# A five-layer gated graph network: the weight products moved ahead of the first gather, and the candidate's input part accumulated in PSUM

## The chip, the cores and the metric

One Trainium2 chip (trn2). The program runs on 8 NeuronCores at once, each on its own four of the 32 graphs, and the cores exchange nothing. The metric is the device time in microseconds (us) of the slowest core, median of several executions.

## What is computed

For each graph of 256 nodes with 128 features, `x` is normalized and rectified to `h`, then goes through five layers of a gated recurrent unit over the graph; the result is added to `x`, normalized and rectified again, and goes through one normalized graph convolution:

```
h = relu(layernorm(x));  A = (adj != 0)
for l in 0..4:
    m   = h @ weight[l];          agg = A^T @ m
    r   = sigmoid(agg @ Wir + h @ Whr + b);   z = sigmoid(agg @ Wiz + h @ Whz + b)
    n   = tanh(agg @ Win + b_in + r * (h @ Whn + b_hn))
    h   = (1 - z) * n + z * h
x = x + h * mask
h = relu(layernorm(x));  x = x + D^-1/2 adj D^-1/2 (h @ W) + bias
```

## The kernel before

A unit k (0 to 19) is one layer of one graph: layer k // 4, graph k % 4. The four graphs of a layer are independent; unit k + 4 needs the new h of unit k. All work is done transposed, features on the partitions, in tiles of 128 partitions by 256 nodes. A product keeps nearly the accuracy of float32 by splitting each factor into a high and a low part (`_hi`, `_lo`, type float32r) and adding three products: hi by hi, lo by hi, hi by lo.

The kernel doesn't multiply h by weight[l] and then by the input weights of the gates. It joins the two once per layer: u[l] = weight[l] times the input weights, 128 by 384 (`unite` and `unite_split`, lines 204 to 221). `unite(0)` and `unite(1)` are one float32 matmul each (two rows of the trace); layers 2 to 4 use three split matmuls, for which ScalarE and GpSimd first split the weights (`w_high`, `w_low`). ScalarE then copies the high part out of PSUM (`u_high`, line 445) and VectorE the low part (`u_low`, line 602).

Each unit is made of these pieces:

- `flip(k)` (TensorE, line 240): h transposed into `ps_t`; `t_high` (ScalarE) and `t_low` (VectorE) split it.
- `gather_hi(k)`, `gather_lo(k)` (lines 257, 267): the sum over neighbours; `p_high`, `p_low` split it.
- `r_h`, `z_h`, `hn` (lines 285 to 287): the recurrent part of the three gates, three matmuls each, with the split recurrent weights `v_hi`, `v_lo`.
- `r_hi` and `r_lo`, `z_p`, `new_p` (lines 296 to 301): the input part of the three gates, three matmuls each with u[l].
- `reset_gate`, `update_gate` (ScalarE sigmoids), `reset_h(k)` (VectorE, line 630: rhn = r * (hn + b)), `add_in(k)` (VectorE, line 637: input part of the candidate plus rhn, in `ps_in`), `candidate(k)` (ScalarE tanh), `new_part`, `new_h` (VectorE) and `old_part` (GpSimd: z * h).

In layer 0 `h` comes from the normalization: `stats1`, `moments1`, `add_eps` on VectorE, `root1` on GpSimd (line 778), then `norm1` on VectorE for graphs 0 and 1 (line 583) and on ScalarE for graphs 2 and 3. `edges(c)` (line 589) turns the adjacency into 0 and 1, `v_high` (ScalarE, line 436) and `v_low` (GpSimd, line 810) split the recurrent weights. After unit 19 come `flip_end`, the second normalization and the convolution; the last graph's is cut in halves (`last_new_part`, `last_x2` and so on) to shorten the end.

Every engine runs its own list of these pieces, written out by hand in a fixed order, and waits at semaphores; nothing is reordered at run time. All loads are issued by SyncE in the order of lines 164 to 179: `xs` are the four graphs, `wr` the recurrent weights with the biases, `wf` the input weights with weight[0], `wm` weight[1] to weight[4], `adjs` the adjacencies. Before its first real work TensorE runs `warm_up` matmuls on a constant.

Of the kernel before, what the change touches and what calls it, by code (L numbers as in the profile page):

```python
# [5 lines left out]
P = 128  # L6


def build(nc, x, adj, adj_t, w_first, w_recur, w_rest, w_tail, out, L):
# [24 lines left out]
    with ctx:  # L34
# [118 lines left out]
        def _(sp):  # L153
# [19 lines left out]
            sp.dma_start(wm[:], w_rest).then_inc(in_rest, 16)  # L173
# [17 lines left out]
        def _(pe):  # L191
# [6 lines left out]
            def keep_up(count):  # L198

                pe.wait_ge(rhn_done, UNITS)  # L200
                for _ in range(count):
                    nc.tensor.matmul(ps_hn[:, 0:P], warm[:], warm[:], start=True, stop=True)

            def unite(l):
# [18 lines left out]
            def flip(k):  # L223
# [678 lines left out]
```

## Time and profile before

| | us |
|---|---|
| median of 3 runs | 81.85 (81.81 to 82.48) |
| span of the profiled execution, slowest core (6) | 80.2 |
| span of the other cores | 79.1 to 79.8 |
| TensorE / VectorE / ScalarE / GpSimd busy in the span | 74.6 / 62.8 / 58.5 / 45.4 |

The profile shows one execution. Its own time outside the program's span isn't recorded with it; the median stands 1.65 us above its span, and that is taken as what lies around the span. A row of a timeline gives start and duration in us, the engine, the line, the operation, and output <- inputs. Matmuls overlap, so the step from one start to the next is what a matmul costs TensorE, not its duration.

### The profile page before, as it was taken

The page shows a single profiled execution, that of the slowest core. Times are in us where ns is not written, and L with a number is a line of the kernel's source. Part 1 is how long each engine was busy: PE and PEld are TensorE (multiplying, and loading weights), DVE is VectorE, ACT ScalarE, POOL GpSimd, SP SyncE. Part 2 cuts the span into 40 slices and gives each one's busy share as a digit, 9 for nine tenths or more (in the row PEclk, how much of TensorE's full clock was granted, in tenths as well). Part 3 has the DMA queues.
Part 4 walks back from the last instruction along what each step waited for, and adds up shares of the span by engine and source line. Part 5 has one row for each costly group of instructions (what it writes and reads, how often), then busy time and mean ns, then how long its engine had stood idle before and what let it go on. Part 6 is the DMA issues. An engine that isn't in the chain of part 4 may idle for free.

```text
span 80.2 us, 1916 instructions; the slowest of 8 cores (79.1 to 80.2 us)
## 1 busy us (share of the span) xinstructions
PE 74.6 (93%) x573; PEld 71.1 (89%) x573; DVE 62.8 (78%) x202; ACT 58.5 (73%) x165; POOL 45.4 (57%) x73
## 2 busy tenths in 40 slices
PE   4979799999999999999999999999999999999940
PEld 4969569989999999999999999999999999877720
DVE  0469789798798987799767879698879999997550
ACT  6123598979999996599867899897979456688410
POOL 4056267467994738146330666469673088785930
PEclk9999999999999999999999999999999999999997
DMA  0969999400000000000000000000000000000053
GB/s 23 198 154 282 306 301 353 152 12 0 0 4 0 0 0 12 0 0 0 0 0 8 0 0 0 0 4 0 0 8 0 0 0 0 0 8 0 0 179 82
DMA packets 2889, 4.19 MB, mean 52 GB/s; under 512 B 320, under 2 KB 1600, under 8 KB 2880
## 3 DMA queue, kind: packets, MB, share of 16 engines
q1 hardware_dynamic: 2736, 3.94, 17.0%
q10 hardware_dynamic: 144, 0.13, 0.5%
q8 instruction: 5, 0.08, 0.4%
q14 instruction: 4, 0.03, 0.1%
HBM read 3.55 MB, written 0.52 MB: 51 GB/s over the span
## 4 chain that ended last, share of the span: by engine, by line
PE 75%; DVE 9%; DMA 7%; issue 3%; SPq 2%; DVEq 0%
DMA adjs<-adj 7%; PE ps_p L257 6%; PE ps_p L267 5%; PE ps_t L240 5%; PE ps_p L363 4%; PE ps_in L296 3%; PE ps_in L301 3%; PE ps_in L297 3%; PE ps_hn L286 2%; PE ps_z L297 2%; PE ps_z L296 2%; PE ps_r L285 2%; PE ps_hn L285 2%; PE ps_r L297 2%; PE ps_r L296 2%
## 5 line engine op out<-in xcount | busy, mean ns | idle before, releaser
L833 POOL TENSOR_TENSOR zh<-z_g,h 128x256 f32<-128x256 f32 x20 | 14.9, 746 | 15.3 <-ACT z_g L487 15.2
L826 POOL TENSOR_TENSOR h_lo<-h,h_hi 128x256 fp32r<-128x256 f32 x16 | 11.7, 739 | 6.6 <-ACT h_hi L475 6.6
L630 DVE SCALAR_TENSOR_TENSOR rhn<-ps_hn,wr,r_g 128x256 f32<-128x256 f32 x20 | 9.5, 477 | 2.6 <-ACT r_g L481 1.8
L487 ACT ACTIVATE z_g<-ps_z,b_rz 128x256 f32<-128x256 f32 x19 | 9.0, 472 | 3.1 <-PE ps_z L301 2.7
L492 ACT ACTIVATE ps_in<-ps_in,wr 128x256 f32<-128x256 f32 x20 | 8.9, 446 | 2.1 <-DVE ps_in L637 1.9
L481 ACT ACTIVATE r_g<-ps_r,b_rz 128x256 f32<-128x256 f32 x19 | 9.0, 473 | 1.8 <-PE ps_r L301 1.8
L637 DVE TENSOR_TENSOR ps_in<-ps_in,rhn 128x256 f32<-128x256 f32 x20 | 8.6, 428 | 1.4 <-PE ps_in L301 0.8
L643 DVE SCALAR_TENSOR_TENSOR ps_in<-z_g,ps_in 128x256 f32<-128x256 f32 x19 | 8.1, 425 | 1.8 <-ACT ps_in L492 1.4
L471 ACT ACTIVATE p_hi<-ps_p 128x256 fp32r<-128x256 f32 x20 | 7.7, 383 | 1.6 <-PE ps_p L267 1.5
L257 PE MATMUL ps_p<-edge,n_hi 128*128 128x256 f32 x40 | 8.2, 287 | 0.6 <-DVE edge L589 0.4
L623 DVE TENSOR_TENSOR p_lo<-ps_p,p_hi 128x256 fp32r<-128x256 f32 x20 | 8.3, 415 | 0.4 <-ACT p_hi L471 0.3
L267 PE MATMUL ps_p<-edge,n_lo 128*128 128x256 f32 x40 | 8.2, 287 | 0.0
L649 DVE TENSOR_TENSOR h<-zh,ps_in 128x256 f32<-128x256 f32 x19 | 7.8, 412 | 0.5 <-POOL zh L833 0.3
L240 PE MATMUL ps_t<-ident,h 128*128 128x128 f32 x40 | 7.7, 273 | 0.5 <-DVE h L583 0.5
L617 DVE TENSOR_TENSOR n_lo<-ps_t,n_hi 128x256 fp32r<-128x256 f32 x16 | 6.7, 418 | 0.8 <-ACT n_hi L467 0.7
L475 ACT ACTIVATE h_hi<-h 128x256 fp32r<-128x256 f32 x16 | 6.7, 418 | 0.4 <-DVE h L649 0.2
L257 PEld LDWEIGHTS ps_p<-edge,n_hi 128*128 128x128 f32 x40 | 6.1, 189 | 1.0 <-issue 1.0
L467 ACT ACTIVATE n_hi<-ps_t 128x256 fp32r<-128x256 f32 x16 | 6.1, 384 | 0.8 <-PE ps_t L240 0.7
L296 PE MATMUL ps_in<-p_hi,u_hi 128*128 128x256 f32 x21 | 6.3, 298 | 0.1
L196 PE MATMUL ps_p<-warm 128*128 128x128 f32 x30 | 5.2, 344 | 1.1 <-DVE warm L737 1.1
L267 PEld LDWEIGHTS ps_p<-edge,n_lo 128*128 128x128 f32 x40 | 6.2, 189 | 0.0
L285 PE MATMUL ps_r<-h_hi,v_hi 128*128 128x256 f32 x19 | 6.1, 323 | 0.0
(158 smaller groups left out, 258.6 us busy)
## 6 DMA issues: line engine op xcount, KB each, us to landing
adjs<-adj SPq DMA_DIRECT2D x4, 256.0 KB, 6.8
adjts<-adj_t SPq DMA_DIRECT2D x4, 256.0 KB, 7.4
xs<-x SPq DMA_DIRECT2D x4, 128.0 KB, 3.8
out<-y SPq DMA_DIRECT2D x3, 128.0 KB, 2.3
wf<-w_first SPq DMA_DIRECT2D x1, 256.0 KB, 6.0
wm<-w_rest SPq DMA_DIRECT2D x1, 256.0 KB, 7.0
wt<-w_tail SPq DMA_DIRECT2D x1, 196.0 KB, 7.3
wr<-w_recur SPq DMA_DIRECT2D x1, 195.0 KB, 2.7
```

Of the source, the lines that this page charges most:

```text
L240: last = nc.tensor.transpose(tile(ps_t, t), tile(src, t), ident[:])
L257: nc.tensor.matmul(p_bank[k][:, 0:N], tile(n_hi[c], i), edge[c][:, i * N:(i + 1) * N], start=(i == 0), stop=False)
L267: last = nc.tensor.matmul(p_bank[k][:, 0:N], tile(n_lo[c], i), edge[c][:, i * N:(i + 1) * N], start=False, stop=(i == K - 1))
L285: nc.tensor.matmul(o[:, 0:N], tile(v_hi, q), h_hi[c][:], start=True, stop=False)
L296: nc.tensor.matmul(o[:, 0:N], tile(u_hi[l], q), p_hi[c][:], start=start, stop=False)
L481: nc.scalar.activation(r_g[graph(k)][:], r_bank[k][:, 0:N], ACT.Sigmoid, bias=b_rz[:, 0:1]).then_inc(r_done, 1)
L487: nc.scalar.activation(z_g[graph(k)][:], z_bank[k][:, 0:N], ACT.Sigmoid, bias=b_rz[:, 1:2]).then_inc(z_done, 1)
L492: nc.scalar.activation(a, a, ACT.Tanh, bias=b_ih[:, 2:3]).then_inc(n_done, 1)
L630: nc.vector.scalar_tensor_tensor(rhn[c][:], ps_hn[:, 0:N], b_hh[:, 2:3], r_g[c][:], ALU.add, ALU.mult).then_inc(rhn_done, 1)
L637: nc.vector.tensor_tensor(a, a, rhn[graph(k)][:], ALU.add).then_inc(cand_done, 1)
L826: nc.gpsimd.tensor_tensor(h_lo[c][:], h[c][:], h_hi[c][:].bitcast(F32), ALU.subtract).then_inc(h_lo_done, 1)
L833: nc.gpsimd.tensor_tensor(zh[c][:], z_g[c][:], h[c][:], ALU.mult).then_inc(zh_done, 1)
```

## The change

- **Loads.** `wf` and `wm` are loaded second and third, behind graph 0's x and ahead of `wr`; `adjs[0]` goes ahead of `xs[2]`.
- **Weight products.** All five u[l] are plain float32 matmuls ahead of the first gather, behind ten warm-up matmuls (the five that followed `flip(0)` are dropped). `unite_split`, `w_high` and `w_low` go. u[0] is split by ScalarE and VectorE as before; u[1] to u[4] are copied out of PSUM by ScalarE (`copy_u`) and split later by GpSimd (`u_high`, a cast, and `u_low`). `unite(4)` waits until `copy_u(1)` has emptied its bank.
- **Candidate.** `hn(k)` writes to one of three banks `ps_c`; `reset_h(k)` writes r * (hn + b) back in place; `new_p(k)` waits for it and accumulates the input part on top. `add_in` goes. `hn(k)` waits for the new h of unit k - 3 (banks come round).
- **Order.** The lists of all five engines are written anew. Four of the places: `r_h(0)` and `z_h(0)` move behind the first gather; on VectorE `stats1(1)` and what follows it move behind `u_low0`, `t_low(0)` and `first_n_lo(0)`; `new_p(k)` moves back in TensorE's list; in the end `hn(19)` moves behind `r_lo(19)`.

The diff, cut to its core:

```diff
             load_x(0)
+            sp.dma_start(wf[:], w_first).then_inc(in_first, 16)
+            sp.dma_start(wm[:], w_rest).then_inc(in_rest, 16)
             sp.dma_start(wr[:], w_recur).then_inc(in_recur, 16)
             load_x(1)
+            load_adj(0)
             load_x(2)
-            load_adj(0)
-            sp.dma_start(wf[:], w_first).then_inc(in_first, 16)
             load_adj(1)
             load_x(3)
             load_adj(2)
-            sp.dma_start(wm[:], w_rest).then_inc(in_rest, 16)
             load_adj(3)
...
-                    pe.wait_ge(t_lo, unite_after[l] + 1)
+                if l == 4:
+                    pe.wait_ge(u_copied, 1)
                 nc.tensor.matmul(u_bank[l][:, 0:W3], w, w_ih_t, start=True, stop=True).then_inc(u_ready, 1)
-            def unite_split(l):
...
-                nc.tensor.matmul(o, wm_hi[:, w], wi_hi[:], start=True, stop=False)
-                nc.tensor.matmul(o, wm_lo[:, w], wi_hi[:], start=False, stop=False)
-                nc.tensor.matmul(o, wm_hi[:, w], wi_lo[:], start=False, stop=True).then_inc(u_ready, 1)
...
             def hn(k):
                 h_split(k)
-                if k:
-                    pe.wait_ge(rhn_done, k)
-                gate_h(ps_hn, 2, k, True).then_inc(hn_ready, 1)
+                if k == 1:
+                    pe.wait_ge(u_copied, 2)
+                if k == 2:
+                    pe.wait_ge(r_done, 2)
+                if k >= 3:
+                    pe.wait_ge(h_done, k - 2)
+                gate_h(c_bank[k], 2, k, True).then_inc(hn_ready, 1)
...
             def new_p(k):
-                if k == 1:
-                    pe.wait_ge(r_done, 1)
-                if k >= 2:
-                    pe.wait_ge(h_done, k - 1)
-                gate_p_hi(ps_in[k % 2], 2, k, True)
-                gate_p_lo(ps_in[k % 2], 2, k).then_inc(in_ready, 1)
+
+                pe.wait_ge(rhn_done, k + 1)
+                gate_p_hi(c_bank[k], 2, k, False, True)
+                gate_p_lo(c_bank[k], 2, k, True).then_inc(in_ready, 1)
...
-                nc.vector.scalar_tensor_tensor(rhn[c][:], ps_hn[:, 0:N], b_hh[:, 2:3], r_g[c][:], ALU.add,
-                                               ALU.mult).then_inc(rhn_done, 1)
-
-            def add_in(k):
-                a = ps_in[k % 2][:, 0:N]
-                dve.wait_ge(in_ready, k + 1)
-                dve.wait_ge(rhn_done, k + 1)
-                nc.vector.tensor_tensor(a, a, rhn[graph(k)][:], ALU.add).then_inc(cand_done, 1)
+                a = c_bank[k][:, 0:N]
+                nc.vector.scalar_tensor_tensor(a, a, b_hh[:, 2:3], r_g[c][:], ALU.add, ALU.mult).then_inc(rhn_done, 1)
...
+            def copy_u(l):
                 act.wait_ge(u_ready, l + 1)
+                nc.scalar.activation(u_raw[l][:], u_bank[l][:, 0:W3], ACT.Copy).then_inc(u_copied, 1)
...
+            def u_high(l):
+                pool.wait_ge(u_copied, l)
+                nc.gpsimd.tensor_copy(u_hi[l][:], u_raw[l][:]).then_inc(u_hi_by_pool, 1)
+
+            def u_low(l):
+                pool.wait_ge(u_hi_by_pool, l)
+                nc.gpsimd.tensor_tensor(u_lo[l][:], u_raw[l][:], u_hi[l][:].bitcast(F32), ALU.subtract).then_inc(
+                    u_lo_by_pool, 1)
...
-            warm_up(10); flip(0); warm_up(5); r_h(0); hn(0); z_h(0); flip(1); gather_hi(0)
+            warm_up(10); unite(0); flip(0); unite(1); unite(2); unite(3); unite(4); hn(0)
...
-            root1(0); v_low(); root1(1); root1(2); shift1_of(2); w_low(0); root1(3); shift1_of(3)
+            root1(0); v_low(); root1(1); u_high(1); root1(2); shift1_of(2); join_h(0); root1(3)
```

TensorE at the start of its list, before (`h00` and `h01` are the normalized h of graphs 0 and 1, so the two lines 240 are `flip(0)` and `flip(1)`; 285 to 287 are gate parts of unit 0; line 211 is `unite(0)`):

```order
L196 MATMUL ps_p0<-warm 128x128 x10
L240 MATMUL ps_t<-ident,h00 128x128 x2
L196 MATMUL ps_p0<-warm 128x128 x5
...
L285 MATMUL ps_z<-h_hi0,v_hi 128x256
L286 MATMUL ps_z<-h_hi0,v_lo 128x256
L287 MATMUL ps_z<-h_lo0,v_hi 128x256
L240 MATMUL ps_t<-ident,h01 128x128 x2
L257 MATMUL ps_p0<-edge0,n_hi0 128x256 x2
L267 MATMUL ps_p0<-edge0,n_lo0 128x256 x2
L211 MATMUL ps_in0<-wf 128x384
```

and now (the numbers of the lines are those of the changed kernel: 211 the products, 228 flips, 247 and 257 the gather, 275 to 277 gate parts):

```order
L195 MATMUL ps_p0<-warm 128x128 x10
L211 MATMUL ps_p0<-wf 128x384
L228 MATMUL ps_t<-ident,h00 128x128 x2
L211 MATMUL ps_p1<-wf,wm 128x384
...
L277 MATMUL ps_c0<-h_lo0,v_hi 128x256
L247 MATMUL ps_p0<-edge0,n_hi0 128x256 x2
L257 MATMUL ps_p0<-edge0,n_lo0 128x256 x2
...
L277 MATMUL ps_z<-h_lo0,v_hi 128x256
L228 MATMUL ps_t<-ident,h01 128x128 x2
L275 MATMUL ps_r<-h_hi0,v_hi 128x256
```

The five products stand ahead of the first gather, `flip(1)` behind it, and `r_h(0)` behind `flip(1)`, where it was ahead of both.

GpSimd at the start of its list, before (`inv1_1` is `root1(1)`, whose result `norm1(1)` on VectorE waits for):

```order
L778 TENSOR_TENSOR inv1_0<-ve1_0,minus_half 128x2
L810 TENSOR_TENSOR v_lo<-wr,v_hi 128x384
L778 TENSOR_TENSOR inv1_1<-ve1_1,minus_half 128x2
L778 TENSOR_TENSOR inv1_2<-ve1_2,minus_half 128x2
L783 TENSOR_TENSOR shift1_2<-minus_mean1_2,inv1_2 128x2
```

and now:

```order
L765 TENSOR_TENSOR inv1_0<-ve1_0,minus_half 128x2
L797 TENSOR_TENSOR v_lo<-wr,v_hi 128x384
L765 TENSOR_TENSOR inv1_1<-ve1_1,minus_half 128x2
L801 CAST u_hi1<-u_raw1 128x384
L765 TENSOR_TENSOR inv1_2<-ve1_2,minus_half 128x2
```

`root1(1)` still stands behind `v_low`, and the cast of u[1] now directly behind `root1(1)`.

VectorE around unit 19, before (`rhn3` is `reset_h(19)`, the line 637 `add_in(19)`, 655 `last_new_part(0)`; `x2_2`, `st2_2` and `mv2_2` are the second normalization of graph 2):

```order
L649 TENSOR_TENSOR h2<-zh2,ps_in0 128x256
L690 BN_AGGR mv2_1<-st2_1 128x2 x2
L630 SCALAR_TENSOR_TENSOR rhn3<-ps_hn,wr,r_g3 128x256
L695 SCALAR_TENSOR_TENSOR ve2_1<-mv2_1,ve_d 128x2
L700 TENSOR_SCALAR minus_mean2_1<-mv2_1 128x2
L667 SCALAR_TENSOR_TENSOR x2_2<-ps_in0,wt,xs2 128x128 x2
L637 TENSOR_TENSOR ps_in1<-ps_in1,rhn3 128x256
L681 BN_STATS st2_2<-x2_2 128x6 x2
L690 BN_AGGR mv2_2<-st2_2 128x2 x2
L655 SCALAR_TENSOR_TENSOR ps_in1<-z_g3,ps_in1 128x128
```

and now:

```order
L640 TENSOR_TENSOR h2<-zh2,ps_c0 128x256
L628 SCALAR_TENSOR_TENSOR ps_c1<-ps_c1,wr,r_g3 128x256
L686 SCALAR_TENSOR_TENSOR ve2_1<-mv2_1,ve_d 128x2
L658 SCALAR_TENSOR_TENSOR x2_2<-ps_c2,wt,xs2 128x128 x2
L672 BN_STATS st2_2<-x2_2 128x6 x2
L691 TENSOR_SCALAR minus_mean2_1<-mv2_1 128x2
L681 BN_AGGR mv2_2<-st2_2 128x2 x2
L646 SCALAR_TENSOR_TENSOR ps_c1<-z_g3,ps_c1 128x128
```

The addition is gone; between it and the tanh stand now the three matmuls of `new_p(19)` on TensorE.

## Rows read from the trace of the kernel before

**Rows 1.** TensorE's waits behind the first, that for the warm-up's constant: total, times, longest

```profile
PE ps_t L240 <- DVE h L583: 0.5, 1, 0.5
PE ps_p L257 <- DVE edge L589: 0.4, 1, 0.4
```

**Rows 2.** Busy time of each engine by stretch (us from the span's start), core 6

```profile
core 6: us, PE busy (x) PEld busy (x) DVE busy (x) ACT busy (x) POOL busy (x), PEclk, DMA share, GB/s
...
20.00:60.00 40.00, 40.00 (x336) 40.00 (x335) 33.03 (x88) 34.52 (x102) 24.00 (x33) 1.00 0.01 2
```

**Rows 3.** Timeline of TensorE: first gather, first weight product, and a later wait

```profile
9.05 0.48 PE L257 MATMUL ps_p<-edge,n_hi 128*128 128x256 f32 x2 [0.44 <-DVE edge L589]
...
9.61 0.81 PE L211 MATMUL ps_in<-wf 128*128 128x384 f32 x2
...
10.72 0.28 PE L286 MATMUL ps_p<-h_hi,v_lo 128*128 128x256 f32 x1
10.84 0.28 PE L287 MATMUL ps_p<-h_lo,v_hi 128*128 128x256 f32 x1
11.25 0.48 PE L257 MATMUL ps_p<-edge,n_hi 128*128 128x256 f32 x2
```

**Rows 4.** Chain that ended last: weight products on TensorE, start and step

```profile
9.77 0.64 PE ps_in L211 x2
...
16.71 0.66 PE ps_t L211 x2
...
22.55 0.17 PE ps_t L219
```

**Rows 5.** SyncE's issues, core 6, start and duration

```profile
1.16 0.43 SPq L165 DMA_DIRECT2D wr<-w_recur  x1
...
2.58 0.43 SPq L159 DMA_DIRECT2D adjs<-adj  x1
```

**Rows 6.** Issue to landing of the four adjs, the first the quickest, on cores 6 and 0

```profile
DMA to landing us min/median/max: 5.9/6.8/7.2
...
DMA to landing us min/median/max: 4.7/5.8/6.7
```

**Rows 7.** Timelines of ScalarE, VectorE and GpSimd in the front, core 6

```profile
3.93 0.52 ACT L436 ACTIVATE v_hi<-wr 128x384 fp32r<-128x384 f32 x1 [1.69 <-DMA wr<-w_recur]
...
3.69 0.16 DVE L574 TENSOR_TENSOR ve<-mv,eps 128x2 f32<-128x2 f32 x1
6.07 0.47 DVE L574 TENSOR_TENSOR ve<-mv,eps 128x2 f32<-128x2 f32 x1
7.53 0.58 DVE L583 TENSOR_SCALAR h<-xs,mv,inv 128x128 f32<-128x128 f32 x2
...
5.53 1.00 POOL L810 TENSOR_TENSOR v_lo<-wr,v_hi 128x384 fp32r<-128x384 f32 x1 [0.81 <-DVE h L583]
6.62 0.70 POOL L778 TENSOR_TENSOR inv<-ve,minus_half 128x2 f32<-128x2 f32 x1
```

**Rows 8.** Costliest groups: VectorE's and ScalarE's parts of the candidate's chain

```profile
L630 DVE SCALAR_TENSOR_TENSOR rhn<-ps_hn,wr,r_g 128x256 f32<-128x256 f32 x20 | 9.5, 477 | 2.6 <-ACT r_g L481 1.8 <-PE ps_hn L287 0.8
L481 ACT ACTIVATE r_g<-ps_r,b_rz 128x256 f32<-128x256 f32 x19 | 9.0, 473 | 1.8 <-PE ps_r L301 1.8
L637 DVE TENSOR_TENSOR ps_in<-ps_in,rhn 128x256 f32<-128x256 f32 x20 | 8.6, 428 | 1.4 <-PE ps_in L301 0.8
```

**Rows 9.** Timelines of VectorE and GpSimd in the end, core 6

```profile
68.39 0.45 DVE L630 SCALAR_TENSOR_TENSOR rhn<-ps_hn,wr,r_g 128x256 f32<-128x256 f32 x1
...
70.39 0.29 DVE L655 SCALAR_TENSOR_TENSOR ps_in<-z_g,ps_in 128x128 f32<-128x128 f32 x1
...
74.08 0.74 DVE L712 TENSOR_SCALAR h<-t,inv2d 128x128 f32<-128x128 f32 x1 [0.43 <-POOL inv2d L837]
...
74.02 1.40 POOL L841 TENSOR_TENSOR x<-x,wt 128x256 f32<-128x256 f32 x2
```

More of the change, by code:

```diff
@@ L198, in keep_up @@
             def keep_up(count):
[L200 removed]
+                pe.wait_ge(h_done, UNITS - 1)
                 for _ in range(count):
[L202 removed]
+                    nc.tensor.matmul(ps_c[0][:, 0:P], warm[:], warm[:], start=True, stop=True)
             def unite(l):
@@ L398, in _ @@
             pe.wait_ge(warm_ready, 1)
-            warm_up(10); flip(0); warm_up(5); r_h(0); hn(0); z_h(0); flip(1); gather_hi(0)
-            gather_lo(0); unite(0); r_h(1); z_h(1); gather_hi(1); gather_lo(1); r_hi(0); r_lo(0)
-            flip(2); z_p(0); r_hi(1); new_p(0); gather_hi(2); r_lo(1); z_p(1); hn(1); gather_lo(2)
-            flip(3); new_p(1); r_h(2); r_hi(2); hn(2); unite(1); z_h(2); r_lo(2); z_p(2)
-            gather_hi(3); gather_lo(3); new_p(2); flip(4); r_h(3); r_hi(3); z_h(3); z_p(3)
@@ new lines, in _ @@
+            gather_hi(0); gather_lo(0); z_h(0); flip(1); r_h(0); r_hi(0); z_p(0); gather_hi(1)
+            r_lo(0); gather_lo(1); r_h(1); z_h(1); hn(1); r_hi(1); flip(2); r_lo(1); z_p(1)
+            gather_hi(2); gather_lo(2); new_p(0); hn(2); r_h(2); flip(3); new_p(1); r_hi(2); z_h(2)
+            r_lo(2); z_p(2); gather_hi(3); gather_lo(3); flip(4); r_h(3); hn(3); new_p(2); r_hi(3)
+            r_lo(3); z_h(3); gather_hi(4); flip(5); z_p(3); gather_lo(4); r_h(4); gather_hi(5)
+            flip(6); gather_lo(5); new_p(3); r_hi(4); r_lo(4); z_h(4); z_p(4); gather_hi(6); hn(4)
@@ new lines, in _ @@
+            hn(5); gather_lo(6); r_h(5); r_hi(5); r_lo(5); flip(7); new_p(4); z_h(5); hn(6); z_p(5)
+            new_p(5); r_h(6); r_hi(6); r_lo(6); z_h(6); flip(8); gather_hi(7); z_p(6); gather_lo(7)
+            hn(7); new_p(6); r_h(7); r_hi(7); r_lo(7); gather_hi(8); flip(9); gather_lo(8); z_h(7)
+            z_p(7); r_h(8); r_hi(8); new_p(7); hn(8); gather_hi(9); r_lo(8); gather_lo(9); flip(10)
+            z_h(8); z_p(8); r_h(9); gather_hi(10); new_p(8); flip(11); gather_lo(10); r_hi(9)
+            r_lo(9); z_h(9); hn(9); gather_hi(11); gather_lo(11); z_p(9); new_p(9); flip(12)
@@ new lines, in _ @@
+            r_h(10); r_hi(10); z_h(10); r_lo(10); z_p(10); hn(10); hn(11); gather_hi(12); flip(13)
+            gather_lo(12); r_h(11); r_hi(11); r_lo(11); gather_hi(13); new_p(10); z_h(11); z_p(11)
+            r_h(12); r_hi(12); r_lo(12); gather_lo(13); hn(12); new_p(11); z_h(12); flip(14)
+            r_h(13); new_p(12); z_p(12); r_hi(13); hn(13); gather_hi(14); r_lo(13); flip(15)
+            z_h(13); gather_lo(14); z_p(13); gather_hi(15); r_h(14); r_hi(14); flip(16); r_lo(14)
+            hn(14); gather_lo(15); z_h(14); new_p(13); r_h(15); gather_hi(16); z_p(14)
@@ new lines, in _ @@
+            gather_lo(16); r_hi(15); new_p(14); r_lo(15); flip(17); hn(15); z_h(15); z_p(15); hn(16)
+            r_h(16); gather_hi(17); r_hi(16); r_lo(16); flip(18); new_p(15); z_h(16); gather_lo(17)
+            z_p(16); new_p(16); gather_hi(18); r_h(17); flip(19); r_hi(17); r_lo(17); gather_lo(18)
+            hn(17); z_h(17); z_p(17); flip_end(0); new_p(17); r_h(18); r_hi(18); gather_hi(19)
+            r_lo(18); gather_lo(19); hn(18); z_h(18); flip_end(1); z_p(18); new_p(18); r_h(19)
+            r_hi(19); r_lo(19); hn(19); z_h(19); z_p(19); flip_end(2); new_p(19); conv_g(0)
```

233 lines of the change are left out of this document (102 added, 131 removed).

## The prediction

> **What bounds the kernel now.** I read the waits of each engine first, TensorE's before the others. Behind the one for the warm-up's constant there are two, 0.5 and 0.4 us, and the last ends with the first adjacency [rows 1]. From then on nothing is waited for: the table of stretches shows TensorE busy for 40.0 of the 40 us from 20 to 60, at full granted clock, VectorE for 33.0, ScalarE for 34.5, GpSimd for 24.0 [rows 2]. Busy alone would not prove a bound, so I look at the steps in the timeline: a matmul of 256 columns starts 0.12 us behind the one ahead of it (10.72, 10.84), and a wait shows as a longer step (10.84 to 11.25, so 0.29 lost) [rows 3]. Few such places exist behind 12 us. So from the first gather at 9.05 to about 68 us the kernel takes the time of TensorE's list. What leaves that list is gained, and what delays its start is lost; what leaves VectorE's list gains nothing there by itself. Behind 68 us the end is a chain through several engines.
>
> I count from one place in both kernels: 9.61, where the first weight product starts [rows 3]. By then TensorE has done the first gather, `flip(1)` and all three h parts of unit 0.
>
> **Out of TensorE's list.** `unite(0)` steps 0.64 and `unite(1)` 0.66, and the three split products are nine matmuls of 0.17 [rows 4]: 0.64 + 0.66 + 9 x 0.17 = 2.83. Into it behind the same place comes `r_h(0)`, three steps of 0.12, 0.36 (`z_h(0)` too has moved, but fits into a wait, below). Net 2.47 us less.
>
> **The five products in front.** They cost 5 x 0.65 = 3.2 us, at half the clock 6.5. They run while graph 0's statistics and `v_low` are made, that is until 8.9 (below), from about 5 us on. So they are hidden at the fast level; if TensorE runs at 1.2 GHz all along they end at about 11.5, level with what I find for `flip(1)`, so still nothing. Five warm-up matmuls fewer cost nothing. `copy_u` (four copies on ScalarE, 0.5 each by the copy of `v_hi` [rows 7]) run ahead of the first `p_high`, beside the gather.
>
> **The late weights.** `wr` was issued second and landed 2.7 us later (1.16 to 3.9, where `v_hi` starts) [rows 5, 7]. Now it is fourth, issued at about 2.1, behind 128, 256 and 256 KB; with its own 195 that is 835 KB. Just as many bytes lie before the end of `adjs[0]` in the old order (128 + 195 + 128 + 128 + 256), and that was issued at 2.58 and took 5.9 us on core 6 and 4.7 on core 0 [rows 5, 6]: landed at 8.5 and 7.3. The lower bound is its present 2.7 us: 4.8. I take 7.3, the same bytes on a core where they came faster, since larger rows now stand in front; 4.8 and 8.5 are kept as ends.
>
> From there follow, in a row: `v_high` 0.52 to 7.85; `v_low` 1.00 to 8.9; `root1(1)`, which stands behind it in GpSimd's list, 0.70 [rows 7]. `add_eps(1)` has to be done for it. In the trace that small addition took 0.47 us instead of 0.16, starting at 6.07 within `v_low` (5.53 to 6.53) and ending with it [rows 7]; so I let it end with `v_low` again, at 8.9, and `root1(1)` at 9.75.
>
> Then the new cast of u[1] follows on GpSimd. No row shows a cast there; the nearest is the subtraction of the same 128x384, 1.00 us [rows 7], which I take; 0 and 2.0 are the ends. Does it hold up `norm1(1)` on VectorE, which is released at the same moment? The row of line 712 says so: 74.08 to 74.82 for one half tile, of an operation of the same kind as `norm1`, begun just behind an addition of GpSimd (74.02, two in 1.40) and done as the first of them ends [rows 9]. `norm1(1)`'s two halves took 0.58 [rows 7]. So `norm1(1)` ends at 10.75 + 0.55 = 11.3 instead of 10.35.
>
> The Trainium skill (SBUF — State Buffer, section "Who interferes with whom") has the rule: GpSimd and VectorE share one pair of ports, and whichever starts first holds it for its whole instruction. The rows named above agree with it. By that rule the cast comes first, as it only waits for a copy long done, and speaks against this change; were it not to hold, the time would be that of the first rival.
>
> `flip(1)` can then start at 11.45 and is through at 11.6, with the first gather (adjacency at about 8.6, `edges(0)` behind `add_eps(1)`, gather 9.5 to 10.0) and `z_h(0)` done in the meantime. So the place of 9.61 is reached 2.0 us later, and 2.0 - 2.47 = -0.5.
>
> **Behind it.** The wait of 0.29 for the second adjacency [rows 3] goes, since TensorE now comes there after 12: -0.2, with 0.1 left for others.
>
> **The loop.** `new_p(k)` now waits for `reset_h(k)`: behind it on TensorE stand the next units' parts, so a late one stops everything. From the end of `r_lo(k)` to rhn lie 0.47 (sigmoid) and 0.48 (`reset_h`) [rows 8] and some 0.3 of hand-overs, 1.25 us; in the new list the closest case, units 16 to 18, has about 1.45 us of matmuls in between, the others 1.6 and more. So it holds unless ScalarE or VectorE are an instruction late. VectorE is freer by `add_in`, 8.6 us in all [rows 8]; GpSimd gets seven more operations of about 1 us behind the front and loses one `w_low`, 24 to some 30 of 40 us, and its in-order `h_low` stands in TensorE's way. I take +0.1; the ends are 0 and 2.0 (0.1 for each unit). Returning of the `ps_c` banks costs nothing: `hn(k)` stands behind the `flip` that waits for the same h.
>
> **The end.** Between `reset_h(19)` and the first `last_new_part` lie 2.00 us [rows 9]. `add_in(19)` (0.43 [rows 8]) leaves, three matmuls and their outflow (0.36 + 0.16) come, which is even; but `hn(19)` now stands behind `r_lo(19)`, so the reset gate comes 0.36 earlier, and `conv_x2(2)` no longer stands ahead of the addition. -0.4, ends 0 and -0.6. The rest of the end is as it was.
>
> **Sum** against the execution in the trace: -0.5 - 0.2 + 0.1 - 0.4 = -1.0, so a span of 79.2 for 80.2. The median of the runs, 81.85, lies 1.65 above that span; with the same 1.65 around it: 80.8.
>
> **Rivals.**
> *The front costs less.* The cast doesn't hold `norm1(1)` (-0.95), or `wr` lands near its present 2.7 us. For it: on TensorE's side nothing else waits there; all of the first megabyte may flow faster in larger rows. Against it: row 712. 80.8 - 0.95 = 79.9.
> *The waits of `new_p` eat the gain.* 0.05 us more in each of 20 units is 1.0: 81.8, no change. For it: the margin of 0.2 us in units 16 to 18, and ScalarE's 34.5 of 40. Against it: the freer VectorE.
> *Slower: GpSimd's list ahead of `norm1(1)`.* `v_low`, `root1(1)` and the cast run one behind another on a late `wr`. If it lands at 8.5 as the bytes did on core 6 (+1.2) and the cast takes 2.0 us (+1.0), `flip(1)` starts at 13.65 and the time is 83.0. The change breaks even at `flip(1)` = 12.5 and is slower by 1% from 13.3. For it: the slowest of eight cores counts, and core 6 has the late landing. Against it: other cores' landings.
>
> **How the numbers follow.** A measurement can tell about 1%, 0.8 us, from no change. Forecast 0.45 (own range 80.1 to 81.5; two thirds of it faster by over 1%: 0.30, same 0.15). Front cheaper, 0.22, all faster. `new_p`, 0.17: same 0.13, slower 0.04. Slower, 0.16: slower 0.12, same 0.04. Together faster 0.52, same 0.32, slower 0.16. The range goes from 79.4 (half a us under the first rival; all ends of the front at once would go further) to 82.6, past the no-change case and into the slower one; about 0.1 is left out on each side.
>
> **What would show it.** Right: `flip(1)` at 11 to 12 us with TensorE idle ahead of it for a us or so; the cast at GpSimd directly behind the second `inv` and `norm1(1)` ending half a us behind the cast; then steps of 0.12 with hardly a wait until about 67; the first `last_new_part` near 69.4. Wrong: `norm1(1)` running beside the cast; `wr` landed before 6 or after 8; TensorE waiting for rhn in the loop over 1 us in all; the end no shorter behind `reset_h(19)`.

## The result, and the profile after

The changed kernel takes 87.47 us (87.29 to 87.72, five executions), the kernel before 82.45 (81.81 to 82.48): a ratio of 1.0677, 95% interval 1.0615 to 1.0739. Slower, and above the range. In each of the five executions four of the eight cores ran at a mean granted clock of 0.832 to 0.839 and took 84.7 to 85.9 us, and the other four at 0.994 or more took 78.9 to 80.1; which four changed from one execution to the next. The slowest core is always one of those at the lower clock, so the measured time is theirs.

The view of the cores, profiled execution of the changed kernel (span, mean granted clock):

```profile
core 0: 84.8 us, clock 0.836
...
core 3: 85.5 us, clock 0.835
core 4: 79.5 us, clock 0.997
...
core 6: 79.7 us, clock 1.000
```

Core 6, on which the prediction was worked out, is 0.5 us shorter than before (80.2). What happened on core 0 is in the table of stretches (columns as in [rows 2]):

```profile
9.00:10.00 1.00, 1.00 (x11) 1.00 (x10) 0.80 (x4) 0.55 (x2) 1.00 (x2) 1.00 1.03 314
10.00:11.00 1.00, 0.75 (x7) 0.55 (x6) 1.00 (x7) 0.77 (x3) 0.07 (x1) 0.94 1.18 270
11.00:12.00 1.00, 1.00 (x9) 1.00 (x9) 1.00 (x5) 0.36 (x1) 0.87 (x3) 0.81 0.89 298
20.00:60.00 40.00, 40.00 (x302) 40.00 (x301) 24.56 (x64) 30.38 (x90) 24.85 (x34) 0.81 0.00 1
```

and the same stretch on core 6:

```profile
20.00:60.00 40.00, 40.00 (x337) 39.81 (x336) 27.06 (x71) 32.83 (x100) 26.55 (x37) 1.00 0.01 2
```

The granted clock (third column from the right) leaves 1.00 between 10 and 11 us, is 0.81 from 11 us on and stays there: a value between the two levels of 1.2 and 2.4 GHz. TensorE is busy for all of the 40 us on both cores, but gets through 302 matmuls instead of 337. The steps show it; core 0's timeline of TensorE, from `r_h(0)` to the last `z_p(19)`, with two neighbours in the middle:

```profile
10.74 0.39 PE L275 MATMUL ps_r<-h_hi,v_hi 128*128 128x256 f32 x1
...
40.30 0.30 PE L295 MATMUL ps_r<-p_lo,u_hi 128*128 128x256 f32 x1
40.43 0.30 PE L275 MATMUL ps_z<-h_hi,v_hi 128*128 128x256 f32 x1
...
73.14 0.30 PE L295 MATMUL ps_z<-p_lo,u_hi 128*128 128x256 f32 x1
```

A step is 0.13, where core 6 steps 0.12 as before [rows 3], and the stretch takes 62.4 us (on the other three cores at the lower clock too); on core 6 (11.71 to 68.06) it takes 56.35. That is 11% longer at a clock 19% lower, so the price has to be read from the steps and not from the ratio of the clocks; what makes up the difference no run shows. Busy shares hide all this: a slower matmul is a longer busy time. Before, this stretch was at 1.00 [rows 2].

**The front on core 6** (full clock). TensorE: the warm-up, the first product, `flip(0)`, the last product, the first gather, `flip(1)`, `r_h(0)`:

```profile
1.05 4.64 PE L195 MATMUL ps_p<-warm 128*128 128x128 f32 x20 [1.05 <-DVE warm L728]
5.49 1.54 PE L211 MATMUL ps_p<-wf 128*128 128x384 f32 x2
6.82 0.45 PE L228 MATMUL ps_t<-ident,h 128*128 128x128 f32 x2
...
9.07 0.88 PE L211 MATMUL ps_p<-wf,wm 128*128 128x384 f32 x2
...
10.25 0.40 PE L247 MATMUL ps_p<-edge,n_hi 128*128 128x256 f32 x2
...
11.48 0.41 PE L228 MATMUL ps_t<-ident,h 128*128 128x128 f32 x2 [0.25 <-issue]
11.71 0.36 PE L275 MATMUL ps_r<-h_hi,v_hi 128*128 128x256 f32 x1
```

The other engines there, answering to [rows 7], and the issue and landing of `wf` and `wr` [rows 5, 6]:

```profile
7.06 0.49 ACT L439 ACTIVATE u_hi<-ps_p 128x384 fp32r<-128x384 f32 x1 [4.83 <-PE ps_p L211]
...
8.02 0.52 ACT L435 ACTIVATE v_hi<-wr 128x384 fp32r<-128x384 f32 x1
...
9.53 0.16 DVE L571 TENSOR_TENSOR ve<-mv,eps 128x2 f32<-128x2 f32 x1
...
10.62 0.76 DVE L580 TENSOR_SCALAR h<-xs,mv,inv 128x128 f32<-128x128 f32 x2 [0.20 <-POOL inv L765]
...
8.68 1.00 POOL L797 TENSOR_TENSOR v_lo<-wr,v_hi 128x384 fp32r<-128x384 f32 x1 [3.55 <-ACT v_hi L435]
9.77 0.82 POOL L765 TENSOR_TENSOR inv<-ve,minus_half 128x2 f32<-128x2 f32 x1
10.54 0.50 POOL L801 CAST u_hi<-u_raw 128x384 fp32r<-128x384 f32 x1
...
1.16 0.43 SPq L164 DMA_DIRECT2D wf<-w_first  x1
...
2.10 0.43 SPq L166 DMA_DIRECT2D wr<-w_recur  x1
...
wf<-w_first SPq DMA_DIRECT2D x1, 256.0 KB, 4.2
...
wr<-w_recur SPq DMA_DIRECT2D x1, 195.0 KB, 4.9
```

`flip(1)` starts 0.03 from the predicted 11.45, but by another road. `wr` landed at 2.10 + 4.9 = 7.0; `v_high` started at 8.02 with no wait at all, since it stands in ScalarE's list behind `u_high0`, which waited 4.83 us for the first product. That one starts at 5.49, straight behind the last warm-up matmul and without a wait, as its weights have landed at 5.36 (1.16 + 4.2), and took 1.33 us to the next start where the later products step 0.65. The warm-up too is slow here: 20 rows in the 4.44 us from 1.05 to 5.49, 0.22 each, where core 4 needs 3.68 (1.06 to 4.74); the granted clock is given as 1.00 on both. On core 4 `v_high` does wait for `wr`, by 0.69, and starts at 7.34, as forecast. On core 6 all is later from there by one chain: `v_lo` ends at 9.68 instead of 8.9, `root1(1)` at 10.59 instead of 9.75. The cast then takes 0.50 and not 1.00 and lengthens `norm1(1)` by 0.2 (0.76 for 0.58), and does not hold it by 0.95. Two misses of 0.8 with opposite signs.

**The end on core 6** (answering to [rows 9]): ScalarE's sigmoid and tanh of unit 19, VectorE from a held `negate_mean2` to the first `last_new_part`:

```profile
67.30 0.47 ACT L479 ACTIVATE r_g<-ps_r,b_rz 128x256 f32<-128x256 f32 x1 [0.27 <-PE ps_r L295]
...
69.59 0.45 ACT L490 ACTIVATE ps_c<-ps_c,wr 128x256 f32<-128x256 f32 x1 [0.67 <-PE ps_c L295]
...
66.63 0.68 DVE L691 TENSOR_SCALAR minus_mean<-mv 128x2 f32<-128x2 f32 x1
...
68.10 0.38 DVE L640 TENSOR_TENSOR h<-zh,ps_c 128x256 f32<-128x256 f32 x1
68.40 0.48 DVE L628 SCALAR_TENSOR_TENSOR ps_c<-ps_c,wr,r_g 128x256 f32<-128x256 f32 x1
...
70.00 0.44 DVE L691 TENSOR_SCALAR minus_mean<-mv 128x2 f32<-128x2 f32 x1
...
70.51 0.27 DVE L646 SCALAR_TENSOR_TENSOR ps_c<-z_g,ps_c 128x128 f32<-128x128 f32 x1
```

The reset gate is ready at 67.77, but `reset_h(19)` starts at 68.40, when VectorE's list comes to it; the tanh ends at 70.04 and `last_new_part` starts at 70.51.

So two questions for the runs: what brings the lower clock, and where the 2.5 us taken from TensorE's list went on the cores that kept theirs.

### The profile page after: what moved, and what is told of

It is laid out like the page before. It is cut to its first block, busy times and chain, and to the rows that moved or that the text cites. A ratio compares the mean times of both kernels' runs of the same rounds, so it can differ in the third digit from the quotient of the medians.

```text
span 85.5 us, 1847 instructions; the slowest of 8 cores (79.3 to 85.5 us)
## 1 busy us (share of the span) xinstructions
PE 81.7 (96%) x560; PEld 78.1 (91%) x560; DVE 55.6 (65%) x178; ACT 58.3 (68%) x163; POOL 48.8 (57%) x79
## 4 chain that ended last, share of the span: by engine, by line
PE 96%; DVE 1%; issue 0%
PE ps_p L247 6%; PE ps_t L228 6%; PE ps_p L257 6%; PE ps_p L195 5%; PE ps_p L364 4%; PE ps_c L288 3%; PE ps_c L275 3%; PE ps_c L290 3%; PE ps_c L295 3%; PE ps_c L276 3%; PE ps_c L277 3%; PE ps_r L275 3%; PE ps_z L288 3%; PE ps_z L275 3%; PE ps_z L276 3%; PE ps_r L277 3%
## 5 line engine op out<-in xcount | busy, mean ns | idle before, releaser
L634 DVE SCALAR_TENSOR_TENSOR ps_c<-z_g,ps_c 128x256 f32<-128x256 f32 x19 | 8.1, 426 | 8.1 <-ACT ps_c L490 6.0
L628 DVE SCALAR_TENSOR_TENSOR ps_c<-ps_c,wr,r_g 128x256 f32<-128x256 f32 x20 | 9.8, 489 | 4.8 <-ACT r_g L479 4.0
L490 ACT ACTIVATE ps_c<-ps_c,wr 128x256 f32<-128x256 f32 x20 | 9.0, 449 | 2.1 <-PE ps_c L295 1.7
L257 PE MATMUL ps_p<-edge,n_lo 128*128 128x256 f32 x40 | 9.1, 314 | 0.0
L228 PE MATMUL ps_t<-ident,h 128*128 128x128 f32 x40 | 8.7, 303 | 0.2 <-issue 0.2
L640 DVE TENSOR_TENSOR h<-zh,ps_c 128x256 f32<-128x256 f32 x19 | 7.8, 412 | 0.7 <-POOL zh L823 0.4
L288 PE MATMUL ps_c<-p_hi,u_hi 128*128 128x256 f32 x21 | 7.0, 334 | 0.0
L275 PE MATMUL ps_c<-h_hi,v_hi 128*128 128x256 f32 x21 | 6.5, 312 | 0.0
L295 PE MATMUL ps_c<-p_lo,u_hi 128*128 128x256 f32 x21 | 6.5, 309 | 0.0
L290 PE MATMUL ps_c<-p_hi,u_lo 128*128 128x256 f32 x21 | 6.4, 305 | 0.0
```

Of the source, the lines that this page charges most:

```text
L228: last = nc.tensor.transpose(tile(ps_t, t), tile(src, t), ident[:])
L257: last = nc.tensor.matmul(p_bank[k][:, 0:N], tile(n_lo[c], i), edge[c][:, i * N:(i + 1) * N], start=False, stop=(i == K - 1))
L275: nc.tensor.matmul(o[:, 0:N], tile(v_hi, q), h_hi[c][:], start=True, stop=False)
L288: nc.tensor.matmul(o[:, 0:N], tile(u_hi[l], q), p_hi[c][:], start=start, stop=False, skip_group_check=onto)
L295: return nc.tensor.matmul(o[:, 0:N], tile(u_hi[layer(k)], q), p_lo[graph(k)][:], start=False, stop=True, skip_group_check=onto)
L490: nc.scalar.activation(a, a, ACT.Tanh, bias=b_ih[:, 2:3]).then_inc(n_done, 1)
```

## The experiments

Theory A: the row of float32 products in front brings the lower clock. B: the new loop does. C: the loads do. Runs of one group share a chip and the executions of the kernel before; the five chips are named V to Z. The kernel before was executed 87 times on them, and no core's mean clock was below 0.979 in any.

### Chip V: products taken away, added, or on constants

`e1_no_products`, in TensorE's list (the copies read the input weights):

```diff
-            warm_up(10); unite(0); flip(0); unite(1); unite(2); unite(3); unite(4); hn(0)
+            warm_up(10); unite(0); flip(0); hn(0)
```

> The changed kernel without the weight products of layers 1 to 4 on TensorE; the copies on ScalarE take the input weights instead, so u[1] to u[4] are other numbers of the same kind and size (that part of the computation is left out). All waits behind, the loads, the loop and the end stay. Theory A (the row of float32 products in front brings the lower granted clock): all eight cores stay at 0.99 or above, spans 79 to 81, time 81 to 82.5. Theory B (the loop's denser list or the new order brings it, the front has no part): four cores at about 0.835, spans 85 to 86, time 87 to 88. Theory C (the new order of the loads beside TensorE's work): as B, since the loads are unchanged.

Measured: 84.35 us (83.70 to 88.58, four executions), ratio 1.0235 (1.0102 to 1.0369). Three executions kept 0.958 or more on all cores; in one, cores 0 to 3 fell to 0.84 to 0.86 and it took 88.58. The others are slow for another reason, seen in the stretches of core 2 (9.69 is where `hn(0)` starts after 3.13 us of waiting for `v_lo`):

```profile
8.00:10.00 2.00, 0.31 (x1) 0.34 (x2) 1.71 (x8) 2.00 (x5) 1.35 (x2) 0.73 0.99 313
10.00:13.00 3.00, 3.00 (x15) 3.00 (x15) 2.42 (x11) 1.14 (x4) 1.65 (x4) 0.50 1.04 297
13.00:16.00 3.00, 3.00 (x17) 3.00 (x16) 1.72 (x9) 1.49 (x6) 1.54 (x3) 0.54 0.64 235
20.00:60.00 40.00, 40.00 (x334) 39.62 (x334) 27.67 (x73) 33.31 (x101) 27.27 (x37) 1.00 0.01 2
```

With nothing to do in front TensorE came down to 0.50, the level of 1.2 GHz, just as the loop began. The products also keep the clock up.

`e2_ones`: `matmul(u_bank[l], warm, warm3)` on ones for l = 1 to 4.

> As the kernel without products, but TensorE does four float32 products of the same size on a constant of ones in their place, and nobody reads them (u[1] to u[4] are the input weights again). TensorE is as busy in front as in the changed kernel. Theory A with the data counting: 0.99 or above on all cores, 81 to 82.5. Theory A with only the busy float32 stretch counting: four cores at 0.835, 87 to 88. Theories B and C: four cores at 0.835, 87 to 88.

Measured: 82.08 (81.77 to 82.60, ten executions), 1.0016 (0.9974 to 1.0057); no core below 0.99.

`e3_two`: `unite(3); unite(4)` left out of the list.

> As the kernel without products, but with the products of layers 1 and 2 in front, on the real weights (three products in all with the first; u[1] to u[4] are the input weights). Theory A: less of the stretch, so either 0.99 or above (81 to 82.5) or a lower clock in some executions only; if it is the same 0.835 in every one, three products are enough. Theories B and C: 0.835, 87 to 88.

Measured: 83.41 (82.06 to 84.39, ten), 1.0064 (0.9996 to 1.0132); never near 0.835, but in seven executions one to three cores at 0.979, and such a core mostly took 81 to 83 us instead of 80.

`e4_before_extra`, in the kernel before:

```diff
-            warm_up(10); flip(0); warm_up(5); r_h(0); ...
+            warm_up(10); flip(0); extra(1); extra(2); extra(3); extra(4); r_h(0); ...
```

> The kernel before with the changed kernel's order of the loads and four added float32 products of the weights behind flip(0) in place of the five warm-up matmuls, on real weights, read by nobody; loop and end are those of the kernel before. Theory A: four cores at about 0.835, spans 86 to 88, time 88.5 to 90. Theory B: all cores at 0.99 or above; the products wait for wm at about 6.7 and take 2.7, so the first gate parts start 1 to 2 us later: time 83 to 84.5. Theory C: lower clock as in A.

Measured: 84.53 (84.05 to 84.84, four), 1.0276 (1.0195 to 1.0358), 0.994 or more on all cores. `e2_ones` has the new loop and loads and kept its clock, which speaks against B and C, but only if the changed kernel itself falls on this chip, and that had not been tried.

### Chip W: the changed kernel beside two others

> The changed kernel itself, unchanged, beside the others on their chip. If the lower granted clock belongs to the kernel: four cores at about 0.835, spans 85 to 86, time 87 to 88, in every execution, as in the five shown. If it belongs to a chip or to a moment: all cores at 0.99 or above, spans 79 to 80, time 81 to 82, in most or all executions.

Measured (unchanged kernel): 87.52 (81.94 to 87.94, four). One execution kept full clock on all cores and took 81.94; in the others eight, two and four cores were at 0.83 to 0.84.

`f2_same_copies`: only `copy_u` reads the input weights instead of the bank.

> The changed kernel with all five products on TensorE, but the copies on ScalarE take the input weights, so u[1] to u[4] are other numbers (that part of the computation is left out); it differs from the one with ones only in the operands of four matmuls. Theory A (a row of float32 products on real numbers in front brings the lower clock, and the loop's own numbers have no part): four cores at about 0.835, 87 to 88. If the numbers in layers 1 to 4 decide whether the lower clock is held: it falls at 10 to 12 us, as before, and comes back later, time between 82 and 87. If neither: 0.99 or above, 81.8 to 82.6, as with ones.

Measured: 87.67 (87.60 to 87.72, four), 1.0696 (1.0635 to 1.0757); four to eight cores at 0.83 to 0.84 in all four. So the numbers of layers 1 to 4 are not the cause.

`f3_spread`: ones in front, the real products at four places of the loop, such as

```diff
-r_h(8); r_hi(8); new_p(7)
+r_h(8); r_hi(8); unite(3); new_p(7)
```

> The changed kernel with the products of layers 1 to 4 moved into the loop (each one float32 product of 0.65 in the bank of the flips, its copy and split behind it), and four float32 products on ones, read by nobody, in their old place. All numbers are those of the reference; loop, order and loads are otherwise the changed kernel's. Theory A: no lower clock, spans 82 to 83, time 84 to 85.5 (79.5 to 80.5 of the kernel with ones plus 4 x 0.65 of TensorE's list). Theory B (the loop brings it): four cores at about 0.835, spans 88 to 89, time 90 to 91.

Measured: 86.58 (86.44 to 86.74, four), 1.0571 (1.0509 to 1.0633), 0.995 or more on all cores. The clock is as theory A has it, the time is not: four products cost 4.5 us over the 82.1 of the kernels with ones, not 2.6. TensorE's waits say why (core 6):

```profile
PE ps_t L217 <- DVE n_lo L615: 1.1, 2, 0.8
PE ps_t L236 <- ACT u_raw L445: 0.5, 1, 0.5
```

It waits for the bank of the flips to be read, and again for the copy to empty it.

### Chip X: does it belong to the chip?

> The changed kernel unchanged, as the measure for the three beside it on this chip. Both theories: four or eight cores at about 0.835 in most executions, time 87 to 88; perhaps an execution without, 82.

Measured (unchanged kernel): 82.09 (81.73 to 83.20, ten), 0.9989 (0.9956 to 1.0022); no core below 0.993. On this chip the change makes no difference.

> The kernel with four products on ones once more, now on the same chip and in the same call as the changed kernel (u[1] to u[4] are the input weights). Theory A (the row of float32 products on real numbers brings the lower clock): 0.99 or above on all cores in all executions, 81.7 to 82.6. Rival (the earlier result was the chip's): 0.835 as in the changed kernel, 87 to 88.

Measured (as `e2_ones`): 82.24 (81.84 to 82.65, ten), 1.0009 (0.9980 to 1.0037), 0.99 or more.

> As that kernel, but only the last product is on ones: the first and those of layers 1 to 3 are on the real weights (copies from the input weights again). Theory A with a dose: somewhere between, some executions at 0.835 and some at 1.0, 82 or 87.5. If all are at 1.0, the fifth product is what tips it; if all are at 0.835, four are enough.

Measured (only the product of layer 4 on ones): 82.35 (81.98 to 82.53, ten), 1.0026 (0.9997 to 1.0055), 0.992 or more.

> The kernel before with the changed kernel's loads and five float32 products in front in the changed kernel's places (one ahead of flip(0), four behind it), read by nobody; loop and end are those of before. Theory A in its strong form (the front alone suffices): four cores at 0.835, time 89 to 91. Rival (the front has to meet the changed kernel's first units behind it; with the old ones nothing happens): all at 0.99 or above, 84 to 85, as with the four products.

Measured (`e4_before_extra` with a fifth product ahead of `flip(0)`): 84.85 (84.71 to 85.15, four), 1.0311 (1.0266 to 1.0357), 0.993 or more. Since the changed kernel keeps its clock here too, neither of the last two says anything on what brings the lower one. The chip, or the moment of these runs, has a part in it: each chip was used once, so the two can't be told apart.

### Chip Y: once more, with the products apart, and with other loads

> The changed kernel unchanged, as the measure for the others on this chip. Theory A' (the row of float32 products brings a chip near its limit; whether it goes over depends on the chip): either 0.835 on four or eight cores in most executions and 87 to 88, or 1.0 in nearly all and 81.7 to 82.7, not half of each.

Measured (unchanged kernel): 81.74 (81.55 to 83.29, ten), 0.9971 (0.9935 to 1.0007), full clock.

> Four of the five products on ones (u[1] to u[4] are the input weights). Theory A': 0.99 or above in all executions and 81.8 to 82.6, also where the changed kernel beside it is at 0.835. Rival (chip and moment alone decide, for any kernel with the changed loop): the same clock as the changed kernel beside it.

Measured: 82.07 (81.70 to 82.22, ten), 1.0013 (0.9982 to 1.0044), full clock.

`k3_spaced`: `ones(4)` behind each product.

> The changed kernel with all five real products, and four matmuls on ones, read by nobody, behind each, so that the same products take about twice as long; all numbers are the reference's. At the full clock: front later by 2 to 3.5 us, time 84 to 85.5. Theory A' (the load in a short time counts): full clock also where the changed kernel beside it is at 0.835. Rival (that all five are done in front counts, however far apart): 0.835 there, 89 to 91.

Measured: 85.48 (85.33 to 91.08, five), 1.0416 (1.0331 to 1.0501). Four executions at full clock; in one, cores 4 to 7 were at 0.88 and it took 91.08. So spacing the products is no safeguard, and a chip on which the changed kernel never fell can fall.

`k4_loads`, on the kernel with ones:

```diff
             sp.dma_start(wf[:], w_first).then_inc(in_first, 16)
-            sp.dma_start(wm[:], w_rest).then_inc(in_rest, 16)
             sp.dma_start(wr[:], w_recur).then_inc(in_recur, 16)
             load_x(1)
             load_adj(0)
+            sp.dma_start(wm[:], w_rest).then_inc(in_rest, 16)
```

(the products on ones no longer wait for `wm`).

> The kernel with ones once more, with the weights of layers 1 to 4 (256 KB, which nothing in front then reads) loaded behind the first adjacency instead of third. If the bytes ahead of the recurrent weights and the first adjacency set the start of the loop: 256 KB at the 270 to 300 GB/s of the front are 0.9 us, so flip(1) and the first gather come 0.6 to 1.0 earlier and the time is 81.2 to 81.7 at full clock. If the order of GpSimd's list (the cast ahead of the second normalization) sets it: within 0.2 us of the kernel with ones, 82.0 to 82.4.

Measured: 81.72 (81.31 to 81.99, ten), 0.9952 (0.9917 to 0.9988), 0.35 under the kernel with ones beside it: less than the 0.6 to 1.0 of the bytes. Its slowest core, 7, shows what holds instead (TensorE's first product, then ScalarE):

```profile
5.89 1.63 PE L213 MATMUL ps_p<-wf 128*128 128x384 f32 x2
```

```profile
7.55 0.49 ACT L441 ACTIVATE u_hi<-ps_p 128x384 fp32r<-128x384 f32 x1 [5.32 <-PE ps_p L213]
...
8.51 0.52 ACT L437 ACTIVATE v_hi<-wr 128x384 fp32r<-128x384 f32 x1
```

The first product again starts late and takes 1.42 us to the next start (7.31), and `v_high` comes behind it without waiting for its own data; so on all eight cores of this run, where in `k2_ones` two cores (1 and 5) still wait for `wr`. So neither reason given was the whole: in this trace `v_high` is held by ScalarE's list behind the first product. No run moved `v_high` ahead of `u_high0`, so what that order costs is not shown.

### Chip Z: the end, the wait in front, and the operands

`m1_end`, VectorE's and TensorE's lists:

```diff
-            negate_mean2(0); stats2(1); new_part(18); moments2(1); new_h(18); reset_h(19); scale2(1)
-            conv_x2(2); stats2(2); negate_mean2(1); moments2(2); last_new_part(0); scale2(2)
-            last_new_h(0); last_new_part(1); negate_mean2(2); last_new_h(1); last_x2(0); last_x2(1)
+            negate_mean2(0); new_part(18); new_h(18); reset_h(19); stats2(1); moments2(1); scale2(1)
+            negate_mean2(1); conv_x2(2); last_new_part(0); last_new_part(1); last_new_h(0)
+            last_new_h(1); stats2(2); moments2(2); scale2(2); negate_mean2(2); last_x2(0); last_x2(1)
...
-            keep_up(2); keep_up(1); conv_y(0); flip_last(0); flip_last(1); conv_g(1)
+            keep_up(2); keep_up(1); flip_last(0); flip_last(1); conv_y(0); conv_g(1)
```

> The changed kernel with the end's order altered: on VectorE new_part(18), new_h(18) and reset_h(19) ahead of the statistics of graph 1, and last_new_part and last_new_h ahead of the statistics of graph 2; on TensorE the two flip_last ahead of conv_y(0). Theory E (at full clock the end gave nothing because VectorE's list holds reset_h(19) 0.6 us behind its sigmoid and last_new_part 0.4 behind the tanh): 0.4 to 0.8 less than the changed kernel's 0.997 to 0.999 of the kernel before, so a ratio of 0.989 to 0.994, 81.2 to 81.7. Rival (another chain sets the end): within 0.2 us of the changed kernel, 81.9 to 82.2. Where the chip grants the lower clock, 86.5 to 87.5 instead.

`m3_both`, in addition:

```diff
-            gather_hi(0); gather_lo(0); z_h(0); flip(1); r_h(0); r_hi(0)
+            z_h(0); gather_hi(0); gather_lo(0); r_h(0); flip(1); r_hi(0)
```

> As that, and in front z_h(0) ahead of the first gather and r_h(0) ahead of flip(1), in the time in which TensorE waits there (0.4 us ahead of flip(1), up to 0.9 ahead of the gather on the core where the adjacency lands last). Theory F (this wait is part of what the front cost): another 0.2 to 0.5 less, 80.8 to 81.4, ratio 0.985 to 0.991. Rival (the next piece, r_hi(0), waits for p_hi instead): no more than 0.1 less than with the end alone. At the lower clock 86 to 87.

`m4_both_ones`: that kernel with products 1 to 4 on ones.

> As that, with four of the five products on ones (u[1] to u[4] are the input weights, so that part of the computation is left out). At full clock: the same time as with both orders altered, within 0.4. Theory A': full clock in all executions, also where the two beside it are at 0.835. Rival (chip alone): the clock of the two beside it.

Measured: `m1_end` 89.00 (88.77 to 89.17, eight executions), two to six cores at 0.83 to 0.84 in every one; `m3_both` 88.75 (88.66 to 89.10, eight), 1.0830 (1.0758 to 1.0903), four to eight cores at 0.83 to 0.87 in every one; `m4_both_ones` 83.46 (83.17 to 83.66, six), 1.0173 (1.0130 to 1.0216), no core below 0.994. The stretch from 20 to 60 us on core 4, in `m3_both`:

```profile
20.00:60.00 40.00, 40.00 (x302) 40.00 (x301) 24.57 (x64) 30.87 (x91) 24.34 (x34) 0.81 0.01 1
```

and in `m4_both_ones`:

```profile
20.00:60.00 40.00, 40.00 (x337) 39.79 (x336) 27.05 (x71) 32.83 (x100) 26.42 (x36) 1.00 0.01 2
```

Same chip, lists and loads; what differs is the operands of four products, what the copies read, which `f2_same_copies` cleared, and one thing that was not varied by itself: the kernels with ones fill one more constant first and start the warm-up at 1.46 instead of 1.05. The first products of the two overlap all the same (4.89 to 5.57 in `m3_both`, 5.37 to 5.89 in `m4_both_ones`). Eight of eight against none of six.

Theory E falls: at full clock this end costs 1.3 us (83.46 against 82.1 to 82.2 of the kernels with ones). `m1_end` itself says the same on core 2, at full clock: from the last `z_p` to the start of TensorE's last matmuls it takes 9.94 (67.88 to 77.82), the changed kernel on core 6 8.68 (68.06 to 76.74). `m4_both_ones`, core 6, VectorE, ScalarE and TensorE:

```profile
70.03 0.48 DVE L655 TENSOR_TENSOR h<-zh,ps_c 128x128 f32<-128x128 f32 x2 [0.58 <-POOL zh L828]
```

```profile
72.47 0.88 ACT L504 ACTIVATE h<-x,shift,inv2d 128x128 f32<-128x128 f32 x2 [1.49 <-POOL shift L790]
```

```profile
73.45 1.10 PE L368 MATMUL ps_p<-adjts,h 128*128 128x256 f32 x4 [1.24 <-issue]
```

The last unit's h is hardly earlier: it is complete 3.31 us behind the start of the last `z_p` (67.20 to 70.51), in the changed kernel 3.57 (68.06 to 71.63). VectorE stands ready for it but waits 0.58 for `old_part(19)`, which GpSimd reaches late. And graph 2's statistics, now behind it, make its rectified h late by 1.49 on ScalarE and `conv_g(2)` by 1.24 on TensorE, where it stands ahead of the last graph's convolution. Theory F is not borne out: `m3_both` is 0.25 under `m1_end` at the lower clock, but on cores at full clock the stretch from `flip(1)` to the last `z_p` is 56.5 (`m3_both`, core 0: 11.38 to 67.89) against 56.6 (`m1_end`, core 2: 11.28 to 67.88), although `r_h(0)`, 0.36, has left it (at the lower clock it is 62.3 against 62.65).

No version was found that beats the kernel before; with the real products only the changed kernel itself on chip Y comes near (0.9971, interval touching 1).

## Why the prediction was wrong

**The step that failed** is that the 0.12 us of a matmul, read at a granted clock of 1.00 [rows 2, 3], would hold in the changed kernel. The prediction gave the products in front no price at all, "hidden at the fast level", and had no rival in which work that is hidden in time changes the clock of what follows. On core 0 that stretch alone is 6.05 us longer than on core 6 (62.4 for 56.35), and that is the result: on chip W the same kernel took 81.94 in the one execution that kept its clock and 87.28 to 87.94 in the three that did not.

What brings it: shown is that, on a chip where it happens, making four of the five products on ones instead of weights takes it away (chip Z: 8 of 8 against 0 of 6; chip W, with ones in front: 7 of 8 for the two kernels with real products, 0 of 4). That the later warm-up of the kernels with ones has no part is argued, not shown. On chip Z the loads and the loop behind products on ones don't bring it (`m4_both_ones`), and the fall doesn't need the changed kernel's own numbers in layers 1 to 4 (`f2_same_copies`). Shown too is that the chip, or the moment, decides: on X and Y the changed kernel kept its clock in 20 of 20. Open is whether the old loop behind the same five products would fall (tried only on V and X), how many products it takes (`e3_two` on V, `g3_four` on X), why `e1_no_products` fell once without them, and why `k3_spaced` fell once on Y, where the products in a row never did.

The Trainium skill (TensorE: Matmul & The Clock Gate, section "Seeing it yourself") has a peak-current limit that sets a die to 13/16 of its clock once three of its cores run dense matmuls, for as long as the load lasts, and that ones don't trip. The 0.81 and its lasting to the end agree, and so does it that operands count, though here only four products were on ones and the dense loop behind them was not. It took pairs of cores, not always a whole die. By that rule alone the kernel before, dense on eight cores, would be at 0.81 as well; it never was in 87 executions, so here the measurement decides: dense matmuls were not enough, and one kernel kept its clock where the other lost it, on the same chip.

**Point by point, at full clock** (core 6 of the changed kernel against core 6 of before):
- *Front, +2.0:* the place of 9.61 is reached at 11.71, +2.10. The size holds, its make-up does not. `wr` landed at 7.0, not 7.3, but `v_high` waited for ScalarE's list and through it for the first product; the cast was 0.50, half the value taken; it lengthened `norm1(1)` by 0.2. The forecast's reason for a late `flip(1)`, GpSimd's cast, is wrong by 0.75. The port rule of the prediction is seen in part: `norm1(1)` took 0.76 on the seven cores on which it began up to 0.08 behind the cast, and ended 0.34 behind it on core 6 instead of the 0.55 forecast; on core 3, where it began 0.27 behind, it took 0.59.
- *Products hidden:* in TensorE's own time nearly: the last starts at 9.07 and `v_lo`, which `hn(0)` needs, ends at 9.68. In the clock, no.
- *List, -2.47, and the second adjacency, -0.2, against +0.1 in the loop:* from 9.61 to the last `z_p(19)` at 68.03 it was 58.42, from 11.71 to 68.06 it is 56.35: -2.07 for -2.57. The other cores at full clock gain 1.4 to 1.7. For rhn the list of waits shows no matmul and two weight loads, 0.16 at `new_p(18)` and 0.20 at `new_p(19)`, the second behind this stretch; the missing half us is in small steps, the first matmul of `new_p` stepping 0.15 on average where it stepped 0.13 (20 times, 0.3 us), and the flips. So the margin of 0.2 us was just used up at unit 18 and held elsewhere.
- *End, -0.4:* mis-sized. From the last `z_p` to the first `last_new_part` 2.45 for 2.36. That the reset gate came earlier is right (67.77), but `reset_h(19)` waited for VectorE's turn; the prediction took it as released by the gate alone. One of its signs of being wrong showed here: behind `reset_h(19)` the end is no shorter (68.40 to 70.51, 2.11 for 2.00). `m1_end` shows that the one other order tried there is dearer.
- *Behind the start of the last matmuls:* 2.96 for 3.58, -0.6; on the cores of before this part runs from 3.0 to 3.7, so core 6 tells no effect of the change here.
- Sum on core 6: +2.10 - 2.07 + 0.09 - 0.62 = -0.5, a span of 79.7 for 80.2. Over ten executions each on X and Y the ratio is 0.9989 and 0.9971: without the lower clock the answer was no change, the end and the loop having given 1.0 us less than was counted.

## What to carry to other kernels

Look at the granted clock of every core before reading a busy share, and state it as a condition of any sum of matmul steps; work that fills an engine's idle time is free only if it doesn't change the clock of the work behind it. A result that hangs on the clock wants the same kernel on several chips, and its rival beside it on the same chip. A step that "comes earlier" is worth something only as far as the in-order list that consumes it comes earlier too.

## What the runs showed of the hardware that was not expected

- The granted clock can go to 0.81, between its two levels, at 10 to 11 us and stay to the end of the kernel; a 256-column matmul then steps 0.13 to 0.14 us instead of 0.12, and 302 matmuls instead of 337 fit into 40 us.
- It took cores in pairs (0 and 1, 2 and 3, 4 and 5, 6 and 7): two, four, six or all eight in an execution, with different pairs in successive executions, so that half a die could be at 0.81 and the other half at 1.00.
- Operands count: with four of the products on ones the clock stayed at 0.994 or more in six of six executions, where weights brought it to 0.81 in eight of eight.
- GpSimd's cast of 128x384 from float32 to float32r took 0.50 us, its subtraction of that size 1.00.
- On core 6 the first product took 1.33 us to the next start and the later ones 0.65, and the warm-up ahead of it 0.22 a row where core 4 averaged 0.18, in a stretch in which the granted clock is given as 1.00 throughout.
